# Two Toeplitz slots, a reordered prologue, and half of the within-chunk channels as one fp32 product

## What was changed

- Of each group's 32 channels, 16 stay as three fp16 products; for the other 16 the fp32 kernel values are stored unsplit and multiplied with the fp32 inputs in one product. `kpad` is fp32 words now: a pair of fp16 halves, or one fp32 value. The high and low input halves are made for 16 channels.
- Two Toeplitz slots, used in turn. The second lies over the prologue's temporaries. The last group's load waits for the product before the previous one; the others wait as before.
- The weights of the kernel values are made once for all groups. The last group's kernel values are made ahead of its turns, and lowered inside the previous recurrence.
- Prologue: six segments of batches instead of five for the statistics; the eight last-chunk normalisations move from GpSimd to ScalarE, between its evacuations; two tiles of batch 5 too. VectorE's carry steps come behind the first scaling, and the evacuation of the projected weights later. The group's turns and states stand ahead of its kernel values.

```diff
-    SEGMENTS = (slice(0, 1), slice(1, 2), slice(2, 4), slice(4, 6), slice(6, 8))
-    ACT_PARTS, POOL_PARTS, DVE_PARTS = 6, 3, 1
+    HC, HP = GC // 2, P // 2
+    SEGMENTS = (slice(0, 1), slice(1, 2), slice(2, 4), slice(4, 6), slice(6, 7), slice(7, 8))
+    ACT_PARTS, POOL_PARTS, DVE_PARTS = 7, 3, 1
...
+        toeps = [at.bitcast(F16).rearrange("p (d i k) -> p d i k", d=GC, k=2)
+                 for at in (big[:, 2 * row:4 * row], temps[:, 0:2 * row])]
+        toeps_full = [at.rearrange("p (d i) -> p d i", d=GC) for at in (big[:, 2 * row:4 * row], temps[:, 0:2 * row])]
...
                 sp.wait_ge(k_stored, 64 * g + 64)
-                if g > 0:
+                if g == G - 1:
+                    sp.wait_ge(toep_used, g - 1)
+                elif g >= 1:
                     sp.wait_ge(toep_used, g)
...
-                src = bass.AP(io["kpad"].tensor, g * (GC * 4 * P), [[2, P], [4 * P, GC], [1, 2 * P]])
-                sp.dma_start(toep.rearrange("s d i k -> s d (i k)"), src).then_inc(toep_in, 16)
+                src = bass.AP(io["kpad"].tensor, g * (GC * 2 * P), [[1, P], [2 * P, GC], [1, P]])
+                sp.dma_start(toeps_full[g % 2], src).then_inc(toep_in[g % 2], 16)
...
-                act.activation(xg[:, g % 2, 0], xn[:, g * GC:(g + 1) * GC], ACT.Copy).then_inc(x_hi, 1)
+                act.activation(xg[:, g % 2, 0], xn[:, g * GC:g * GC + HC], ACT.Copy).then_inc(x_hi, 1)
...
-                act.activation(ksb[:, :, 0], psK[:, 0:P], ACT.Copy).then_inc(k_hi, 1)
+                act.activation(ksb[0:HP, :, 0], psK[0:HP, 0:P], ACT.Copy)
+                act.activation(ksb_full[HP:P], psK[HP:P, 0:P], ACT.Copy).then_inc(k_hi, 1)
...
                 for j in range(J):
-                    for q in range(GQ):
+                    for q in range(HQ):
                         for n, (tk, xk) in enumerate(TERMS):
-                            last = pe.matmul(psY[:, j, q], toep[:, J * q + j, :, tk], xg[:, g % 2, xk, J * q + j],
+                            last = pe.matmul(psY[:, j, q], toeps[g % 2][:, J * q + j, :, tk], xg[:, g % 2, xk, J * q + j],
+                    for q in range(HQ, GQ):
+                        last = pe.matmul(psY[:, j, q], toeps_full[g % 2][:, J * q + j], xn[:, g * GC + J * q + j],
+                                         start=False, stop=False, skip_group_check=True)
...
-                tt(xg[:, g % 2, 1], xn[:, g * GC:(g + 1) * GC], xg[:, g % 2, 0], ALU.subtract).then_inc(x_lo, 1)
+                tt(xg[:, g % 2, 1], xn[:, g * GC:g * GC + HC], xg[:, g % 2, 0], ALU.subtract).then_inc(x_lo, 1)
...
+            scaled(0)
+            lower_x(0)
+            lower_k(0)
             complex_product(pairs[:, P_, 0], pairs[:, P_, 1], E_, E_)
...
-            lower_k(0)
-            scaled(0)
-            lower_x(0)
             tables(1)
...
             for g in range(G):
-                recurrence(g)
+                if g == G - 2:
+                    recurrence(g, range(1, 3))
+                    lower_k(g + 1)
+                    recurrence(g, range(3, C - 1))
+                else:
+                    recurrence(g, range(1, C - 1))
```

More of the change, by code:

```diff
@@ L1 @@
+import math
 from contextlib import ExitStack
@@ L47, in mixer @@
     HQ = GQ // 2
+    HC, HP = GC // 2, P // 2
     ROUNDS = GQ // 2
-    SEGMENTS = (slice(0, 1), slice(1, 2), slice(2, 4), slice(4, 6), slice(6, 8))
-    SEGMENT_OF = (0, 1, 2, 2, 3, 3, 4, 4)
-    ACT_PARTS, POOL_PARTS, DVE_PARTS = 6, 3, 1
+    SEGMENTS = (slice(0, 1), slice(1, 2), slice(2, 4), slice(4, 6), slice(6, 7), slice(7, 8))
+    SEGMENT_OF = (0, 1, 2, 2, 3, 3, 4, 5)
+    ACT_PARTS, POOL_PARTS, DVE_PARTS = 7, 3, 1
     with ExitStack() as ctx:
@@ L60, in sem, with temp @@
             return ctx.enter_context(nc.semaphore(name))
+        TEMPS = 4480
+        temps = sb("temps", [P, TEMPS])
+        taken = [0]
+        def temp(shape):
+            size = math.prod(shape)
+            at = temps[:, taken[0]:taken[0] + size]
+            taken[0] += size
+            assert taken[0] <= TEMPS
+            names = "abcd"[:len(shape)]
+            if len(shape) == 1:
+                return at
+            return at.rearrange(f"p ({' '.join(names)}) -> p {' '.join(names)}", **dict(zip(names, shape)))
+        raw = temp([2, Q])
+        ex = temp([5, 2, Q])
+        w = temp([19, Q])
+        pairs = temp([8, 2, Q])
+        prod = temp([2, 2, Q])
+        wp_raw = temp([KD, D])
+        b_cols = temp([KD, P])
+        stats = temp([B, C, 6])
         logs = sb("logs", [Q, P + J])
         par = sb("par", [Q, 4, P])
[L64 to L68, removed]
         powers = sb("powers", [P, 8, Q])
@@ L78, in mixer @@
         nmr = sb("nmr_x", [P, B, C])
-        zeros = sb("zeros", [P, KD, P, 2], F16)
-        wp_raw = sb("wp_raw", [P, KD, D])
+        zeros = sb("zeros", [P, KD, P])
         b1_raw = sb("b1_raw", [E * KF, P])
         b_raw = sb("b_raw", [P, KD])
-        b_cols = sb("b_cols", [P, KD, P])
+        weights = sb("weights", [P, 2, Q, 2 * J])
         mag = sb("mag", [P, 2, GQ, P])
@@ L92, in mixer @@
         tab = sb("tab", [P, 2, 2, GQ, P])
-        step = sb("step", [P, 2, Q, 2])
         tin = sb("tin", [P, 2, 2, 2, P])
-        weights = sb("weights", [P, 2, 2, GQ, 2 * J])
-        ksb = sb("ksb", [P, P, 2], F16)
-        rprod = sb("rprod", [P, 2, GQ, 2, B])
         dd = sb("dd", [P, 2, Q, 2])
@@ L104, in mixer @@
         sprod = big[:, row:row + (C - 1) * D].rearrange("p (h k q c) -> p h k q c", h=2, k=2, q=GQ)
-        toep = big[:, 2 * row:4 * row].bitcast(F16).rearrange("p (d i k) -> p d i k", d=GC, k=2)
-        xg = big[:, 4 * row:6 * row].bitcast(F16).rearrange("p (s k d c) -> p s k d c", s=2, k=2, d=GC)
+        spare = big[:, 7 * row:8 * row]
+        rprod = spare[:, 0:4 * GQ * B].rearrange("p (k q e b) -> p k q e b", k=2, q=GQ, e=2)
+        step = spare[:, 256:256 + 4 * Q].rearrange("p (k q e) -> p k q e", k=2, e=2)
+        ksb = spare[:, 512:512 + P].bitcast(F16).rearrange("p (t k) -> p t k", k=2)
+        toeps = [at.bitcast(F16).rearrange("p (d i k) -> p d i k", d=GC, k=2)
+                 for at in (big[:, 2 * row:4 * row], temps[:, 0:2 * row])]
+        toeps_full = [at.rearrange("p (d i) -> p d i", d=GC) for at in (big[:, 2 * row:4 * row], temps[:, 0:2 * row])]
+        ksb_full = spare[:, 512:512 + P]
+        xg = big[:, 4 * row:5 * row].bitcast(F16).rearrange("p (s k d c) -> p s k d c", s=2, k=2, d=HC)
         tabs = [tab[:, 0], tab[:, 1], big[:, 6 * row:7 * row].rearrange("p (k q t) -> p k q t", k=2, q=GQ)]
@@ L135, in mixer @@
         k_done, k_hi, k_lo, k_stored, toep_in, toep_used = (
-            sem("k_done"), sem("k_hi"), sem("k_lo"), sem("k_stored"), sem("toep_in"), sem("toep_used"))
+            sem("k_done"), sem("k_hi"), sem("k_lo"), sem("k_stored"), [sem("toep_in0"), sem("toep_in1")], sem("toep_used"))
         turned, tin_ready, z_ready, scale_step, rec_step, y_ready, gelu_done = (
@@ L171, in _ @@
                                  allow_slow_non_contiguous=True).then_inc(small_in, 16)
-                    sp.dma_start(wp_raw[:], io["W"].rearrange("(k p) d -> p k d", p=P)).then_inc(w_in, 16)
+                    sp.dma_start(wp_raw, io["W"].rearrange("(k p) d -> p k d", p=P)).then_inc(w_in, 16)
                     sp.dma_start(b1_raw[:], io["b1"].rearrange("e (k p) -> (e k) p", p=P)).then_inc(w_in, 16)
             sp.wait_ge(cst, 2)
-            sp.dma_start(io["kpad"].rearrange("(h p) t k -> p h (t k)", p=P)[:, :, 2 * P:4 * P],
-                         zeros[:].rearrange("p h t k -> p h (t k)")).then_inc(pad_done, 16)
+            sp.dma_start(io["kpad"].rearrange("(h p) t -> p h t", p=P)[:, :, P:2 * P],
+                         zeros[:]).then_inc(pad_done, 16)
             sp.wait_ge(pad_done, 16)
@@ L181, in _ @@
                     rows = slice(g * GC + 2 * J * u, g * GC + 2 * J * u + 2 * J)
-                    sp.dma_start(io["kpad"][rows, 0:P], ksb[N * u:N * u + 2 * J]).then_inc(k_stored, 16)
+                    sp.dma_start(io["kpad"][rows, 0:P], ksb_full[N * u:N * u + 2 * J]).then_inc(k_stored, 16)
                 sp.wait_ge(k_stored, 64 * g + 64)
-                if g > 0:
+                if g == G - 1:
+                    sp.wait_ge(toep_used, g - 1)
+                elif g >= 1:
                     sp.wait_ge(toep_used, g)
-                else:
-                    sp.wait_ge(norm_act, ACT_PARTS)
-                    sp.wait_ge(norm_pool, POOL_PARTS + B)
+                if g == 1:
+                    sp.wait_ge(late_done, CARRIES_AT)
+                    sp.wait_ge(out_of_w, 2)
+                if g == 0:
+                    sp.wait_ge(norm_act, ACT_PARTS + B)
+                    sp.wait_ge(norm_pool, POOL_PARTS)
                     sp.wait_ge(norm_dve, DVE_PARTS)
-                src = bass.AP(io["kpad"].tensor, g * (GC * 4 * P), [[2, P], [4 * P, GC], [1, 2 * P]])
-                sp.dma_start(toep.rearrange("s d i k -> s d (i k)"), src).then_inc(toep_in, 16)
```

(120 more changed lines are left out.)

1 line of the change is left out of this document (removed).

## What the kernel has to compute

```python
K = s4d_kernel(log_dt, log_A_real, A_imag, C_real, C_imag, 1024)   # [256, 1024]: 2 Re sum_n C exp(dtA t)
x_f, k_f = rfft(layernorm(x)^T, 2048), rfft(K, 2048)
y = irfft(x_f * k_f)[..., :1024]                # causal convolution of every channel
attn = gelu(y)^T @ W.T + b
x = x + layernorm(attn)
h = gelu(einsum('etd,edf->etf', tokens(layernorm(x)), w1) + b1)
x = x + layernorm(einsum('etf,efd->etd', h, w2) + b2)
```

## Where the time went without the edit

| | |
|---|---|
| time, median of 3 runs | 662.18 us (661.07 to 663.33) |
| the profiled execution | 662.78 us, span 661.0 us |
| PE busy | 535.7 us (81%) |
| DVE busy | 524.6 us (79%) |
| ACT busy | 400.9 us (61%) |
| POOL busy | 169.0 us (26%) |
| fp16 within-chunk products (L450) | 768, 25.6 us, 198 ns mean by the page |
| Toeplitz loads, issue to landing | 8 of 2048 KB, 10.2 us median |
| last product of the mixer ends | 214.9 us |
| first product of the feed-forward part | 217.3 us |

### One profiled run, no edit

One profiled execution on the slowest core, in us unless ns is written; L12 is line 12 of the kernel. 1 busy time (PEld: TensorE's weight loads), 2 busy tenths in 40 slices (PEclk: granted clock), 3 DMA queues, 4 the chain that ended last, 5 costly groups with the idle time before them and its releaser, 6 DMA issues.

```text
span 661.0 us, 15356 instructions
## 1 busy us (share of the span) xinstructions
PE 535.7 (81%) x6162; PEld 402.8 (61%) x6162; DVE 524.6 (79%) x1217; ACT 400.9 (61%) x661; POOL 169.0 (26%) x234
## 2 busy tenths in 40 slices
PE   3002388777885657999999999999999999999993
PEld 2001276666675424677767777777777777776673
DVE  4989999999993476778888888888888888888443
ACT  2764375666631346766766766767766766767542
POOL 1899443232000022112212211302302212112000
PEclk9555779788896669999999999999999999999997
DMA  7900414454554623303313323222232223100001
GB/s 225 338 2 0 121 39 111 124 131 130 132 147 114 208 95 95 96 1 96 130 40 97 92 77 97 68 101 96 64 103 97 63 99 101 40 5 30 33 33 63
DMA packets 71922, 61.76 MB, mean 93 GB/s; under 512 B 1904, under 2 KB 69680, under 8 KB 71856
## 3 DMA queue, kind: packets, MB, share of 16 engines
q1 hardware_dynamic: 71856, 60.83, 30.5%
HBM read 52.17 MB, written 8.65 MB: 92 GB/s over the span
## 4 chain that ended last, share of the span: by engine, by line
PE 58%; DVE 5%; ACT 2%; POOL 1%; issue 1%; ACTq 0%; POOLq 0%
PE ps_f L1047 25%; PE ps_a L1030 23%; PE ps_z L1009 7%; PE ps_yT L998 2%; PE ps_hT L1019 2%; POOL rstd_c L874 1%; DVE xres L1145 1%; DVE w L1168 1%; DVE stats_c L1149 1%; DVE zproj L1111 1%; DVE yT L1107 0%; ACT hin L908 0%; DVE a L1164 0%; ACT a L925 0%; ACT a L928 0%
## 5 line engine op out<-in xcount | busy, mean ns | idle before, releaser
L1030 PE MATMUL ps_a<-hT,w 128*128 128x512 f16 x768 | 188.3, 382 | 3.8 <-ACT a L928 2.3
L1047 PE MATMUL ps_f<-w,a 128*128 128x256 f16 x1536 | 187.3, 273 | 0.0
L1047 PEld LDWEIGHTS ps_f<-w,a 128*128 128x128 f16 x1536 | 151.3, 98 | 28.3
L925 ACT ACTIVATE a<-ps_a,b_now 128x512 f16<-128x512 f32 x128 | 87.9, 687 | 119.7 <-PE ps_a L1030 119.3
L874 POOL TENSOR_TENSOR rstd_c<-var,minus_half_c 128x4 f32<-128x4 f32 x48 | 63.8, 1330 | 349.2 <-DVE var L1103 349.2
L1164 DVE TENSOR_TENSOR a<-a 128x512 f16<-128x512 f32 x128 | 87.0, 688 | 76.2 <-ACT a L928 75.8
L1030 PEld LDWEIGHTS ps_a<-hT,w 128*128 128x128 f16 x768 | 75.4, 99 | 70.2 <-ACT a L928 2.7
L928 ACT ACTIVATE a<-ps_a,b_now 128x512 f32<-128x512 f32 x128 | 87.2, 681 | 0.7 <-DVE a L1164 0.7
L399 PE MATMUL psT<-constants,tab 128*128 128x128 f32 x96 | 22.0, 370 | 55.1 <-DVE tab L550 40.2
L1009 PE MATMUL ps_z<-wp,yT 128*128 128x256 f16 x384 | 50.6, 285 | 8.8 <-DVE yT L1107 4.7
L399 PEld LDWEIGHTS psT<-constants,tab 128*128 128x128 f32 x96 | 14.2, 184 | 59.6 <-DVE tab L550 40.7
(11 more groups left out here) (170 smaller groups left out, 845.4 us busy)
## 6 DMA issues: line engine op xcount, KB each, us to landing
big<-kpad SPq DMA_DIRECT2D x8, 2048.0 KB, 10.2
w_raw<-in_L_ffn_w_dram SPq DMA_DIRECT2D x16, 1024.0 KB, 5.3
big<-in_L_attn_x_dram SPq DMA_DIRECT2D x8, 1024.0 KB, 11.6
xin<-in_L_attn_x_dram SPq DMA_DIRECT2D x16, 512.0 KB, 5.2
out_dram<-ff SPq DMA_DIRECT2D x16, 512.0 KB, 2.9
b<-in_L_ffn_b_dram SPq DMA_DIRECT2D x8, 128.0 KB, 4.7
kpad<-ksb SPq DMA_DIRECT2D x32, 4.0 KB
local<-in_const_dram SPq DMA_DIRECT2D x1, 290.0 KB, 3.2
```

The source lines that it names most:

```text
L925: act.activation(a16[:, k % 2, 0, f], ps_a[:, f % A_BANKS], ACT.Gelu_apprx_tanh, scale=1.0 / W_SCALE, bias=b)
L1030: last = pe.matmul(ps_a[:, f % A_BANKS], w1[:, k // 2, wk, h, f * P:(f + 1) * P], hT[:, k % 2, xk, h].rearrange("p t n -> p (t n)"), start ...
L1047: last = pe.matmul(ps_f[:, r, t], a16[:, k % 2, ak, f, tokens], w2[:, k // 2, wk, f], start=(t == 0 and f == 0 and n == 0), stop=(t == 1 a ...
```

## Forecast, written ahead of the run

It took the mixer's end to decide, with VectorE setting the mixer's pace and TensorE bounding the unchanged feed-forward part. Savings of 4.5 + 5 + 6 = 15.5 us from 662.2 gave about 646.5 us, range 640 to 654.

## Timing with the edit

Change in run time: -1.4%.

Twenty executions of each kernel: the changed one took 660.4 us in the median (649.64 to 670.25), the kernel before 663.27 us (660.28 to 665.48). Median over median is 0.9957. The comparison's own ratio is 0.9864, 95% interval [0.9829, 0.99]; it leaves out every execution over 1.5% above the fastest of its kernel, which here is 14 of the 20, and so flatters the change. By either number the change is less than 2%.

The account below looks back on a forecast made before the run.

Parts of the forecast that it names:

- What bounds the mixer: In the mixer VectorE runs without a gap, 17.6 us per group; halving the 2.28 us subtraction should save 1.1 us in each.
- The prologue: Before the first recurrence: a filled 2.52 us wait, a halved subtraction and fewer GpSimd normalisations should save 4.5 us.
- the wait for the normalisation factors: In the prologue VectorE waited 2.52 us for these factors; independent steps were to fill that time.
- GpSimd's lighter load: In the prologue GpSimd has eight fewer normalisations beside VectorE; counted within the 4.5 us saving, with no size of its own.
- The groups behind the first: Seven later mixer groups should save 5 us instead of 8, since TensorE's longer products may eat some of the gain.
- The end: Last group: the Toeplitz load lands some 6 us sooner, and the last cross-chunk products, begun at 211.12, start 6 us earlier.
- the next limit: At the mixer's end, VectorE's last recurrence was to bound the last cross-chunk products, ending near 205 us.
- Sixteen fp32 products: In each group's TensorE work they take at most 2.6 us against 1.5 for the fp16 ones replaced, 1.1 us more.
- The clock: TensorE's 1 to 4 us idle per group lies partly at low clock; longer products may cut 8 us of gain to 5.
- the strongest way to a slower result: TensorE's products at low clock, 5.2 us against 1.5, pace every group, 3 us each; with later prologue 668 us; slower 0.03.

## Review

### Why the prediction was wrong

**Main cause of the outcome.** The change does make the mixer 11.6 us shorter, but only while TensorE keeps 2.4 GHz. In both executions of 658.7 us that were traced the clock falls to 1.2 GHz behind a short wait, and a group with the new fp32 products does not lift it again. The last group's within-chunk products (by Toeplitz matrices) and cross-chunk products (what earlier chunks carry in) then took 16.8 us of unbroken work at 1.2 GHz, where an execution of 649.7 us took 9.0 us, and the mixer ended 8.5 us later; that turns 649.7 us into 658.7. With TensorE held for 7.3 us ahead of that group, it took 16.8 us with the fp32 products and 9.0 us with fp16 products alone, 7.8 us apart. By their mean clocks thirteen of the twenty executions of the changed kernel look like the one of 658.7 us; three took 650 us. With all the fp32 products taken out the kernel took 655.6 us in the median of 6, the unedited change beside it 656.1 in the median of 4.

**What bounds the mixer: right at full clock.** The prediction had VectorE as the pace setter and took 1.1 us from each group for the halved subtraction. Measured: 2.28 to 1.22 us, and the group from 17.58 to 16.53 us.

**The prologue, 4.5 us expected: right in size, not in every part.** The first recurrence began 5.2 us earlier (81.94 to 76.73 us). But the wait for the normalisation factors was not filled: 1.40 us of the 2.52 remained, and the normalisation behind it began 1.45 us later (50.03 to 51.48 us). All of the lead arose behind it: from there to the first recurrence VectorE took 25.3 us instead of 31.9. In this stretch 1.06 us are the halved subtraction, 2.4 us of small steps now stand ahead of it, and the first three products over 128x256 in it took 0.64 to 0.70 us before and 0.42 to 0.56 after. That GpSimd's lighter load made the small steps faster, as the prediction had it, was not tested by itself.

**The groups behind the first, 5 us expected: right at full clock.** The store of kernel values led by 5.3 us in the second group (94.14 to 88.89 us) and by 10.6 us in the seventh (179.21 to 168.57). That is the full 1.05 us in each of five steps; nothing of it was eaten.

**The end, 6 us expected: mis-sized, 1.0 us even at full clock.** The lead of 10.6 us grew only to 11.6 at the last product. The load did come in time, as the prediction said, and VectorE's last recurrence, which the prediction took for the next limit, ended at 195.1 us. But the last cross-chunk products began at 199.5, because TensorE's own work had become the limit: it began the last group's within-chunk products at 194.3, right behind the previous group and a 0.76 us wait for the gelu, and needed 5.2 us for them. This path was not in the prediction, and it was made longer by one number that was too small. Sixteen fp32 products were put at no more than 2.6 us, from fp32 instructions of 128x128 that took 0.66 us for four. These are transposes. The trace shows each fp32 product as two instructions, and four of them take 0.92 us from start to start, 0.23 us each: 3.7 us for sixteen. A whole within-chunk part, from its start to that of the cross-chunk part, takes 5.2 us for 2.9 before, 2.3 us more instead of 1.1. By an estimate from these numbers the right size would have closed about half of the 4.4 us: with 1.2 us less in each of the last two groups, the last cross-chunk products would begin near 197.1 us, still 2 us behind the recurrence. The Trainium skill, "FP8 and Floating Point Precision", "TensorE Precision Notes", states that a true fp32 product goes through the array in four passes. That agrees in direction with the trace, where one fp32 product takes 0.23 us and the three fp16 products that it replaces 0.093 us (2.97 us for 32 channels).

**The clock: the step that failed.** The prediction's sum allowed 3 us for TensorE's longer products and the low clock together, over all groups. It had no term for a group that stays at 1.2 GHz from its first product to its last while TensorE is busy. The prediction priced the low clock for the changed half (5.2 us) only as the strongest way to a slower result, with every group slow, and gave that side 3 chances in 100. Measured: one group in the typical execution, and 8.5 us for it. In the kernel before, 96 fp16 products that began at 206.53 us at 1.2 GHz had the full clock from 210.3 us; in two changed kernels such products took 5.3 us, and the cross-chunk part behind them 3.8 us at full clock. With the fp32 products among them that is not so: 9.6 to 9.7 us of within-chunk work, and 7.1 us of cross-chunk work behind it, at a granted clock of 0.50 or 0.51. This stands in five stretches: the last group in two traces of the unedited change, the last group behind the hold, and the fifth group (behind DMA waits of 2.11 and 1.76 us) in the two kernels that had fp16 products in the last group alone. The Trainium skill, "TensorE: Matmul & The Clock Gate", "What's actually happening", describes a gate whose default is the half rate and which activity opens. By that rule the fp16 runs agree, 5.3 us for the within-chunk part and 3.8 us behind it; the fp32 runs do not agree if activity means TensorE being busy, since it was busy for 16.46 of 16.5 us at 0.50. The measurement decides: in these runs it counted what was computed, not only that something was.

**The sum.** 662.2 less 15.5 us is 646.7, not 646.5; this changes nothing. At full clock the mixer gained 11.6 us for the 15.5 forecast, and three of the twenty executions lie within the range of 640 to 654 us. The low stretch in most of the others puts the median at 660.4, outside it.

**What stays open.** The thirteen executions at 658 to 663 us have the clock (0.913 to 0.920) of the traced ones (0.919), so one long low stretch each is likely; two such executions of the unedited change and one of the kernel with its last group as fp16 products were traced, not all. For the four at 666 to 670 us there is no trace. What in the mixed group keeps the clock low was not separated. It is not the fp32 type alone: in each of these traces another group's fp32 transposes, with its state or kernel-value products, lifted the clock from 0.50 (at 184 to 185 us in the two of the unedited change and in the one held with fp32 products, at 174 us in the two kernels with fp16 products in the last group alone). Nor is it the width of 64 columns alone, which the fp16 products have too. Open is also what makes the clock fall behind 0.76 us of waiting in one execution and not in another.

### What to carry to other kernels

Time an exchange of many cheap products for fewer fp32 ones on TensorE at both clocks, and look at whether the clock comes back inside it: a change can win 13 us in the one execution that is profiled and 3 us in the median. Compare the list of all executions, each with its granted clock, before reading one trace. And size a product by rows of the same operation and operands, not by a transpose.

### What the runs showed of the hardware that was not expected

- The granted clock stayed at 0.50 through 16.5 us in which TensorE was busy for 16.46, with products of 12 fp16 and 8 fp32 instructions in turn and then 128 fp32 instructions of 32 rows and 56 columns. In the typical execution it had risen 13 us earlier, after 3.4 us at 0.50 that fp32 transposes of 128x128 and state products (128 rows, 56 columns) filled.
- It fell behind waits of 0.76 and 0.60 us in two traces of the same kernel, and in a third it did not fall behind 0.76 us at the same place; elsewhere the last wait of over 1 us ahead of a fall was 1.64, 1.76 or 2.11 us.
- An fp32 product of 128x128 by 128x64 takes 0.23 us at 2.4 GHz and 0.44 us at 1.2 GHz (four from start to start in 1.74 us), and shows as two instructions.
